# Vision transformer with routed experts: the first two row tiles fetched early and completed by one-hot products

### What does this kernel compute?

```python
score = softmax(xf @ Wg + bg); gate = max(score); idx = argmax(score)
pos   = rank of the token among those of its expert      # a cumulative sum of one-hot rows
keep  = pos < cap                                        # cap = 76
buf   = zeros((16, cap, 256)).at[idx, pos].add(where(keep, xf, 0))
hid   = relu(einsum('ecd,edh->ech', buf, W1) + b1)       # 256 -> 1024
y     = einsum('ech,ehd->ecd', hid, W2) + b2             # 1024 -> 256
out   = where(keep, y[idx, pos] * gate, 0);  h = h + out
```

### What does the change do?

Row tiles 0 and 2 (passes 0 and 1) are no longer loaded after all scatters to be transposed. Their normalized rows are loaded once the first six token tiles are scattered ("xl"), before the other four scatters; for token tiles 6 to 9 ScalarE makes one-hot rows over the first 256 slots ("hot"), and TensorE adds the transposed rows of these tokens and the transposed loaded tiles in PSUM (`Xp`, in the banks of `Op` and `PTp`). The 29 dummy products are gone. VectorE waits for the sum of exponents before it finishes a slot, so that a scatter waits for one semaphore. The late part's residual in each group of three passes comes after the hidden rows of that part. The residual and other columns of all tiles are still loaded after all scatters, in another order on SP. All values in `GOAL`, and so possibly the order of all work, are new.

```diff
+SENT = 6
-GOAL = {"exp": 51.8, "z": -33.6, "xs": 71.5, ...}
+GOAL = {"exp": -150.7, "z": -1535.9, "xs": 86.6, ..., "xl": -3241.9, "hot": 547.4}
-        "pool": {..., "scat": 1.9},
+        "pool": {..., "scat": 1.35},
 # needs()
+        step("dve", "cnt", 0, t, ("pe", "cnt", 0, t), ("act", "exp", 0, t))
+        step("pool", "scat", 0, t, ("act", "exp", 0, t), ("dve", "cnt", 0, t), ("sp", "xl", 0, 0) if t >= SENT else ("sp", "z", 0, PIECES - 1))
+        if t >= SENT:
+            step("act", "hot", 0, t, ("dve", "cnt", 0, t))
+            step("pe", "hot", 0, t, ("act", "hot", 0, t), ...)
+    step("sp", "xl", 0, 0, ("pool", "scat", 0, SENT - 1), ("pe", "s", 1, PAIRS - 1))
 # SP
+                if kind == "xl":
+                    sp.wait_ge(s_full, 2 * PAIRS)
+                    sp.wait_ge(scattered, 16 * SENT)
+                    for p in range(2):
+                        sp.dma_start(xe[:, pair_tile(p), DIM:2 * DIM], xbuf[128 * p:128 * p + 128, DIM:2 * DIM]).then_inc(xn_here, 16)
 ...
-            for t in range(0, XTILES, 2):
+            sp.wait_ge(pair_turned, 2)
+            for t in (4, 0, 2, 6, 8, 10):
                 sp.dma_start(xe[:, t, :], xbuf[128 * xrow[t]:128 * xrow[t] + 128, :]).then_inc(xe_loaded[t], 16)
 # GpSimd
+                    if n == 0:
+                        pool.wait_ge(l_zero, 16 * PIECES)
                     pool.wait_ge(slots_ready, n + 1)
-                    pool.wait_ge(se_ready, n + 1)
-                    pool.wait_ge(l_zero, 16 * PIECES)
+                    if n >= SENT:
+                        pool.wait_ge(xn_here, 32)
                     eng.indirect_dma_start(out=xbuf, ...)
 # TensorE
+                elif kind == "hot":
+                    if n == SENT:
+                        pe.wait_ge(on_ready, 2 * PAIRS)
+                        pe.wait_ge(pt_ready, 2 * PAIRS)
+                    pe.wait_ge(hot_ready, n - SENT + 1)
+                    r = rows(n)
+                    if n == TILES - 1:
+                        pe.wait_ge(xn_here, 32)
+                    for p in range(2):
+                        if n == TILES - 1:
+                            for kc in range(KC):
+                                mm(Xp[p][:, kc * 128:(kc + 1) * 128], xe[:, pair_tile(p), DIM + kc * 128:DIM + kc * 128 + 128], ident, is_transpose=True,
+                                   start=False, stop=False, skip_group_check=True)
+                        for kc in range(KC):
+                            ins = mm(Xp[p][:, kc * 128:(kc + 1) * 128], xnd[0:r, n, kc * 128:kc * 128 + 128], hot[0:r, n - SENT, p * 128:(p + 1) * 128],
+                                     start=n == SENT and kc == 0, stop=n == TILES - 1, skip_group_check=True)
+                        if n == TILES - 1:
+                            ins.then_inc(pair_turned, 1)
 ...
-            pe.wait_ge(p_ready, 2 * PAIRS)
-            for n in range(29):
-                mm(Sp[:, n % 2, 0:128], ones[:, :], ident[:, :], start=True, stop=True)
             for use in last_uses:
                 emptied(pe, use)
-            turn(Yp[0], pair_tile(0)).then_inc(pair_turned, 1)
-            first_half(0)
-            turn(Yp[1], pair_tile(1)).then_inc(pair_turned, 1)
-            turn(Yp[0], late_tile(0)).then_inc(late_turned, 1)
             for g in range(EXP // 4):
-                if g:
-                    first_half(3 * g)
+                first_half(3 * g)
                 first_half(3 * g + 1)
+                if g == 0:
+                    turn(Yp[0], late_tile(0)).then_inc(late_turned, 1)
                 turn_hidden(3 * g)
 # ScalarE
+                elif kind == "hot":
+                    ...
+                    act.wait_ge(slotf_ready, n - SENT + 1)
+                    link(eng.activation(hot[0:r, n - SENT, :], slotrow[0:r, :], ACT.Abs, scale=-1.0, bias=slotf[0:r, n:n + 1]))
+                    eng.activation(hot[0:r, n - SENT, :], hot[0:r, n - SENT, :], ACT.Relu, scale=-1.0, bias=1.0).then_inc(hot_ready, 1)
 ...
+            for p in range(2):
+                act.wait_ge(pair_turned, p + 1)
+                take_pair(Xp[p], p, 1)
             act.wait_ge(scattered, 16 * TILES)
             for t in range(1, XTILES, 2):
                 act.dma_start(xe[:, t, :], ...)
 # VectorE, "cnt"
+                    dve.wait_ge(se_ready, n + 1)
                     link(eng.tensor_scalar(late[0:r, :], ...))
+                    if n >= SENT:
+                        eng.scalar_tensor_tensor(out=slotf[0:r, n:n + 1], ...).then_inc(slotf_ready, 1)
+                        dve.wait_ge(slotf_ready, n - SENT + 1)
+                        eng.tensor_copy(sloti[0:r, n:n + 1], slotf[0:r, n:n + 1]).then_inc(slots_ready, 1)
 ...
-                for part in range(3):
+                for part in range(2):
                     residual(3 * g + part)
                 result(3 * g)
                 hidden(3 * g + 2)
+                residual(3 * g + 2)
                 result(3 * g + 1)
                 result(3 * g + 2)
```

More of the change, by code:

```diff
@@ L109, in constants @@
     turn = (np.arange(SEQ - 1 + TROWS)[None, :] % SEQ == np.arange(SEQ)[:, None]).astype(np.float32)
-    return {"k_turn": turn, "k_tab": tab, "k_mask": mask.astype(mybir.dt.np(BF16)), "k_empty": empty.reshape(128, -1)}
+    return {"k_slot": np.arange(2 * 128, dtype=np.float32)[None, :], "k_turn": turn, "k_tab": tab, "k_mask": mask.astype(mybir.dt.np(BF16)), "k_empty": empty.reshape(128, -1)}
 def score_order(w):
@@ L211 @@
 PAIR, TILE, LAYER, EAGER = 6.86, 7.45, 114.2, 1000
-GOAL = {"exp": 51.8, "z": -33.6, "xs": 71.5, "tabs": -496.4, "cs": -850.2, "bs": -901.3, "asum": 179.0, "qs": -23.1, "fB": 377.8,
[4 rows of a table removed]
+GOAL = {"exp": -150.7, "z": -1535.9, "xs": 86.6, "tabs": -2423.8, "cs": -3716.3, "bs": -1293.9, "asum": 325.2, "qs": 28.8, "fB": 74.4,
[4 rows of a table added]
 COST = {"pe": {"tb": 1.6, "cs": 0.5, "bs": 4.3, "qs": 0.3, "fB": 1.75, "fW": 1.75, "bo": 0.9, "tok": 2.6, "lnt": 0.23, "qk": 3.47, "v": 0.88, "s0": 0.68, "s1": 0.58,
-               "pt": 0.53, "pv": 0.56, "ot": 0.19, "proj": 0.88, "ffn": 0.88, "log": 0.54, "cnt": 0.16},
+               "pt": 0.53, "pv": 0.56, "ot": 0.19, "proj": 0.88, "ffn": 0.88, "log": 0.54, "cnt": 0.16, "hot": 0.9},
         "dve": {"cw": 2.9, "cs": 2.75, "bs": 0.45, "qs": 0.6, "qz": 1.38, "wo": 1.8, "bo": 0.36, "tok": 1.1, "tokn": 1.03, "lns": 0.58, "s": 1.55,
                 "pv": 0.66, "proj": 0.45, "ffn": 0.36, "ffnr": 0.46, "log": 0.85, "cnt": 0.93},
-        "pool": {"tabs": 6.0, "xs": 0.85, "tok": 1.13, "lns": 1.22, "km": 1.2, "lnx": 0.75, "scat": 1.9},
-        "act": {"xs": 2.14, "asum": 2.2, "lnx": 0.52, "fB": 0.5, "fW": 0.5, "lnt": 0.27, "qk0": 0.95, "qk1": 2.0, "v": 0.3, "s": 0.63, "pt": 0.46, "ot": 0.2, "ffn": 0.33, "log": 0.25, "exp": 0.65},
-        "sp": {"v": 6.78, "a1": 0.8, "z": 0.6, "w": 0.7, "b2": 3.4}}
+        "pool": {"tabs": 6.0, "xs": 0.85, "tok": 1.13, "lns": 1.22, "km": 1.2, "lnx": 0.75, "scat": 1.35},
+        "act": {"xs": 2.14, "asum": 2.2, "lnx": 0.52, "fB": 0.5, "fW": 0.5, "lnt": 0.27, "qk0": 0.95, "qk1": 2.0, "v": 0.3, "s": 0.63, "pt": 0.46, "ot": 0.2, "ffn": 0.33, "log": 0.25, "exp": 0.65, "hot": 0.85},
+        "sp": {"v": 6.78, "a1": 0.8, "z": 0.6, "w": 0.7, "b2": 3.4, "xl": 5.0}}
 MODE, SWITCH = {"s": 1, "pv": 2}, 0.09
@@ L309, in needs @@
         step("pe", "cnt", 0, t, ("dve", "log", 0, t))
-        step("dve", "cnt", 0, t, ("pe", "cnt", 0, t))
-        step("pool", "scat", 0, t, ("act", "exp", 0, t), ("dve", "cnt", 0, t), ("sp", "z", 0, PIECES - 1))
+        step("dve", "cnt", 0, t, ("pe", "cnt", 0, t), ("act", "exp", 0, t))
+        step("pool", "scat", 0, t, ("act", "exp", 0, t), ("dve", "cnt", 0, t), ("sp", "xl", 0, 0) if t >= SENT else ("sp", "z", 0, PIECES - 1))
+        if t >= SENT:
+            step("act", "hot", 0, t, ("dve", "cnt", 0, t))
+            step("pe", "hot", 0, t, ("act", "hot", 0, t), *([("dve", "pv", 1, PAIRS - 1), ("act", "pt", 1, PAIRS - 1)] if t == SENT else []), *([("sp", "xl", 0, 0)] if t == TILES - 1 else []))
     step("sp", "a1", 0, 0)
+    step("sp", "xl", 0, 0, ("pool", "scat", 0, SENT - 1), ("pe", "s", 1, PAIRS - 1))
     for x in range(PIECES):
@@ L348, in wanted @@
         return GOAL["wo"]
-    if kind in ("cs", "bs", "asum", "qs", "fB", "fW", "wo", "bo", "tabs"):
+    if kind in ("cs", "bs", "asum", "qs", "fB", "fW", "wo", "bo", "tabs", "xl"):
         return GOAL[kind]
@@ L371, in wanted @@
         return GOAL[kind] + PAIR * (TILE_IMGS * n // 2) + LAYER * l
-    if kind in ("proj", "ffn", "ffnr", "log", "exp", "cnt", "scat"):
-        return GOAL[kind] + PAIR * last_pair(n) + LAYER * (l or kind in ("log", "exp", "cnt", "scat"))
+    if kind in ("proj", "ffn", "ffnr", "log", "exp", "cnt", "scat", "hot"):
+        return GOAL[kind] + PAIR * last_pair(n) + LAYER * (l or kind in ("log", "exp", "cnt", "scat", "hot"))
     return GOAL[kind] + PAIR * n + LAYER * l
@@ L585, in tower @@
         idx = sb("idx", [128, XTILES], U32)
```

(48 more changed lines are left out.)

### What did one profiled run look like?

One profiled execution on the slowest core, in us unless ns is written; L12 is line 12 of the kernel. 1 busy time (PEld: TensorE's weight loads), 2 busy tenths in 40 slices (PEclk: granted clock), 3 DMA queues, 4 the chain that ended last, 5 costly groups with the idle time before them and its releaser, 6 DMA issues.

```text
span 338.2 us, 8858 instructions
## 1 busy us (share of the span) xinstructions
PE 318.2 (94%) x3244; PEld 230.8 (68%) x3244; DVE 195.9 (58%) x532; ACT 171.4 (51%) x485; POOL 132.1 (39%) x245
## 2 busy tenths in 40 slices
PE   4997999999999999999999999788999999999993
PEld 3785778788897888888888788584464464464461
DVE  4356999748358967765956999821252351351350
ACT  0949945575546676666665576611450450450440
POOL 2147787724325874556644553640003012012012
PEclk9899999999999999999999999969999999999999
DMA  6999900000000051430013417939999998974300
GB/s 226 409 391 415 428 35 20 23 21 23 17 25 13 21 164 53 166 117 24 18 40 83 176 52 261 378 108 363 385 391 389 349 397 323 347 288 151 108 10 13
DMA packets 38234, 61.05 MB, mean 181 GB/s; under 512 B 10591, under 2 KB 29000, under 8 KB 37840
## 3 DMA queue, kind: packets, MB, share of 16 engines
q1 hardware_dynamic: 33912, 51.14, 43.0%
q10 hardware_dynamic: 2632, 7.10, 5.5%
q0 software_dynamic: 1648, 2.24, 2.0%
HBM read 54.21 MB, written 8.48 MB: 185 GB/s over the span
## 4 chain that ended last, share of the span: by engine, by line
PE 76%; DVE 10%; issue 4%; POOL 4%; DMA 3%; ACT 1%; DVEq 0%; POOLq 0%
PE bank L1108 13%; PE bank L1075 13%; PE bank L961 9%; PE bank L1014 5%; PE bank L991 5%; PE bank L1001 4%; PE bank L972 4%; PE bank L1086 4%; PE bank L1030 3%; PE bank L1037 3%; PE bank L946 3%; PE bank L937 2%; PE bank L1020 2%; DVE st L1308 2%; PE bank L895 2%
## 5 line engine op out<-in xcount | busy, mean ns | idle before, releaser
L862 POOL DMA_INDIRECT out<-mid,idx x12 | 11.7, 976 | 97.6 <-DVE mid L1497 97.6
L843 POOL TENSOR_TENSOR mid<-mid,tab 128x608 f32<-128x608 f32 x32 | 38.3, 1203 | 28.1 <-PE bank L991 21.1
L1108 PE MATMUL bank<-early,mid 128*64 128x256 f32 (+1 forms) x448 | 43.7, 381 | 0.0
L1271 ACT ACTIVATE mid<-bank,cols 128x64 f32<-128x64 f32 (+1 forms) x128 | 25.8, 331 | 25.1 <-PE bank L1086 25.1
L1075 PE MATMUL bank<-early,mid 128*64 128x512 f32 (+1 forms) x192 | 36.2, 596 | 0.7 <-ACT mid L1254 0.7
L1108 PEld LDWEIGHTS bank<-early,mid 128*64 128x64 f32 (+1 forms) x448 | 25.3, 123 | 15.8 <-issue 2.9
L1401 DVE TENSOR_REDUCE mx<-bank 102x16 f32<-102x608 f32 x32 | 25.2, 787 | 18.3 <-PE bank L991 18.1
L961 PE MATMUL bank<-xnT,attn 128*128 128x256 f32 (+1 forms) x160 | 34.8, 371 | 0.7 <-DVE attn L1349 0.7
L961 PEld LDWEIGHTS bank<-xnT,attn 128*128 128x128 f32 x160 | 29.0, 190 | 4.3 <-issue 1.3
L828 POOL TENSOR_TENSOR rs<-rs,mhalf 128x1 f32<-128x1 f32 (+2 forms) x50 | 29.5, 591 | 4.2
L937 PE MATMUL bank<-early 128*128 128x256 f32 (+2 forms) x120 | 28.1, 395 | 0.0
(11 more groups left out here) (161 smaller groups left out, 630.0 us busy)
## 6 DMA issues: line engine op xcount, KB each, us to landing
early<-in_w SPq DMA_DIRECT2D x52, 512.0 KB, 7.8
expert_in<-k_empty SPq DMA_DIRECT2D x6, 514.0 KB, 26.2
early<-in_xf SPq DMA_DIRECT2D x4, 768.0 KB, 16.8
early<-in_xt ACTq DMA_DIRECT2D x4, 768.0 KB, 22.6
xnT<-in_w SPq DMA_DIRECT2D x4, 512.0 KB, 7.9
tokens<-in_w SPq DMA_DIRECT2D x4, 512.0 KB, 8.6
attn<-in_w SPq DMA_DIRECT2D x4, 512.0 KB, 8.6
mid<-expert_in SPq DMA_DIRECT2D x6, 257.0 KB, 6.1
```

What stands on the lines that cost most here:

```text
L843: eng.tensor_tensor(km[:, n % 2], bc(kT[:, :, n * PCOLS:(n + 1) * PCOLS], 2, 4), bc(bc(quarterm[:, :], 2, PCOLS), 1, KC), ALU.mult).then_i ...
L1108: ins = mm(Yp[m % 2][a * width:(a + 1) * width, 0:DIM], hT[:, m % 2, c, a * width:(a + 1) * width], w2s[e % W2_SLOTS][:, c, :], start=c == ...
L1271: ins = eng.activation(hT[:, m % 2, c, a * width:(a + 1) * width], Tp[0][:, c * 128 + a * width:c * 128 + (a + 1) * width], ACT.Relu, bias ...
```

### How fast was the old version?

| what | value |
|---|---|
| median of three runs | 338.93 us |
| the profiled execution's own time / its span | 340.15 / 338.2 us |
| mean granted TensorE clock | 0.984 |
| TensorE busy | 318.2 us (94%) |
| VectorE, ScalarE, GpSimd busy | 195.9, 171.4, 132.1 us |
| the chain that ended last, by engine | PE 76%, DVE 10%, issue 4%, POOL 4%, DMA 3%, ACT 1% |
| L1194, one activation of 128x256 on ScalarE | 600 ns (mean of 30) |
| DMA busy share, 210 to 220 / 220 to 230 / 230 to 300 us | 1.03 / 0.46 / about 1.0 |
| TensorE busy in 216 to 222 us | 2.80 of 6.00 us |

### Faster or slower?

The edit cost 0.71% of the run time.

The changed kernel takes 342.43 us (median of seven runs, 340.45 to 343.85) against 338.93 us of the kernel before: 1.0071 times as long, 95% interval 1.0040 to 1.0102. The two medians lie 3.5 us apart; the ratio, which has the interval, is used throughout, and applied to 338.93 us it says 2.4 us more.

What follows compares the result with a forecast made beforehand. The prediction took one chain of waits, last routing result through scatter and load to the first expert product, as the bound: start 5.9 us earlier, less 1 to 1.5 for the clock, 4.8 saved, 4.5 kept, giving 334.4 us (330.5 to 338.5).

Steps and rivals of the forecast that it cites:

- What bounds the stretch: Around the experts' start: kernel waits for the chain last routing result (223.20), scatter, row-tile load, first product (231.52), not TensorE's arithmetic.
- The forecast for the hidden rows: After the two first halves: hidden transposes, at 239.66 before, come near 234.8, so 4.8 us saved.
- a little: Ahead of the experts: loss by the reordered work, named only in the slow scenario, without a size of its own.
- the weight stream has little slack: Expert stage: reason to keep 4.5 us of the 4.8 us saved.
- The first product was forecast at 225.6: After 223.20: activations, eight half-clock products (about 0.8 us) and a copy (about 0.4); first product 5.9 us earlier than 231.52.
- The clock was charged 1 to 1.5 us for the missing dummies: First two halves: without dummies the clock rises 2 to 3 us after the start, costing 1 to 1.5 us more.
- The strongest way to the other side: Early fetch queues behind weights, lands at 228 or later, holds scatters and first product: about 342 us; slower by over 1%: 0.09.

### Why was the prediction wrong?

Forecast were 334.4 us, 330.5 to 338.5, since the experts would start 5.9 us sooner, 4.8 us of it would be left after the first two passes, and 4.5 us at the end. Measured were 342.43 us, by the ratio 2.4 us slower than before. The main cause is the new order of all work: the kernel before with the new order alone took 342.90 us, 3.8 us more. The second, nearly as large, is a new wait for weights, which ate almost all that the early row tiles gained. With both taken away the change gains 2.9 us (336.54 us), still less than the 4.5 us forecast.

Two marks leave the differing start of the executions out: the first and the last of VectorE's 32 reductions of attention. By them it reads like this (profiles; us):

| kernel | first to last reduction | last reduction to first product of experts 4 to 7 | last reduction to end | first reduction to end | ratio of measured times |
|---|---|---|---|---|---|
| before | 151.95 | 53.5 | 134.0 | 285.9 | 1 |
| before, new order | 153.75 | 55.4 | 135.9 | 289.6 | 1.0111 |
| changed | 153.92 | 50.7 | 135.5 | 289.4 | 1.0071 |
| changed, W2 of experts 4 and 5 loaded later | 153.90 | 50.8 | 131.8 | 285.7 | 1.0013 |
| changed, old order, W2 loaded later | 151.79 | 50.3 | 131.3 | 283.1 | 0.9916 |

- **What bounds the stretch** (the chain from the last slot over scatter and load to the first product): right in its mechanism, and its size only in part. Between the two kernels in the new order, the change brought the transposes of the first hidden rows 5.2 us forward and the second group 55.4 - 50.7 = 4.6 us; in the old order (with W2 later) it was 4.6 and 53.5 - 50.3 = 3.2 us. The forecast for the hidden rows was 4.8 us. That it was met there is partly luck: the first product came only 4.4 us (new order) or 3.8 us (old) sooner in place of 5.9, but the clock cost nothing where 1 to 1.5 us were charged. In the old order TensorE then waited 1.1 us for a row tile of the second group, for which the sum had no term.
- **The order was taken as neutral.** This is the step that failed most. The prediction let the reordered work lose "a little" only in its scenario for the other side, and its sum has no term for it. Alone it cost 3.8 us; with the change and the moved W2 in place it cost 3.3 us (ratios 1.0013 and 0.9916). Of the 3.8 us, 1.8 lie between the first and the last reduction of attention, where TensorE stood idle for 2.3 us from 180 to 200 us in place of 1.0, and 1.9 lie behind, since the last scatters come later. Which of the new order's changes does this was not tried.
- **The weights were priced at 0.3 us** ("the weight stream has little slack"). They cost about 4 us in the profile of the changed kernel: TensorE waited 2.3 us for W1 of experts 6 and 7, and the product behind the wait took 5.35 us in place of 3.60, at a granted clock of 0.66 from 260 to 265 us. Full speed is 2.4 GHz and the lower level 1.2. The engine had stood idle for 2.3 us just before; the granted clock was still 1.00 then, and 0.50 from about 261 to 264 us, when the product ran. Moving 2 MB of W2 (of experts 4 and 5) behind the W1 of 6 and 7 took 3.7 us off the changed kernel behind the last reduction (in measured times 0.6%, about 2 us, from a ratio of 1.0071 to 1.0013, with intervals of 0.3% each way; why that step is smaller stays open); the same move in the kernel before changed nothing (1.0006). The Trainium skill ("TensorE: Matmul & The Clock Gate", section "What's actually happening") describes the reduced clock as the default, from which activity releases the array; the slow product right behind an idle stretch (5.35 us in place of 3.60) agrees.
- **Why the weights were late was not in the sum.** An earlier start of TensorE makes the demand earlier; the supply became later. The last scatter landed at 230.92 instead of 227.15, and only then does SP issue the row tiles and the weights. Two things moved it: the last slot came 21.6 us behind the last reduction in place of 19.0, 1.1 us of it by the new order (20.1 with the order alone), the rest as one-hot products at half clock ran ahead of the last counts; and the landing took 3.77 us in place of 2.81, in a stretch that the result's stores and three weight loads now filled. These had been pushed there by SP's wait for the sixth scatter: the stores start at 218.48 in place of 208.59, and the DMA share from 212 to 216 fell from 1.02 to 0.19. With the new order alone, which has no such wait, they start at 207.22, the share is 0.95 there, and the last scatter lands in 2.81 us. The Trainium skill ("DMA: Bandwidth & Descriptors", section "Anatomy of one DMA — SWDGE (gpsimd) path") says that the DMA engines don't wait on semaphores themselves, as the wait happens on the issuing sequencer before dispatch; the hole in the DMA share behind SP's wait agrees. With the counts of the last tiles put ahead of all one-hot products the last scatter was issued 1.1 us sooner and landed 0.7 us later all the same (342.91 us), so the order of counts alone doesn't cure it. That the stores and weight loads are what delays the scatter was not tried by itself.
- **The first product was forecast at 225.6 and started at 228.7.** From the last slot to the first product about 2.4 us were forecast and 3.2 measured (225.53 to 228.73); most of the miss is the late slot, at 225.53 in place of 223.20 (both are starts of the instruction that writes it, 0.2 us before it is ready).
- **The clock was charged 1 to 1.5 us for the missing dummies.** That was wrong the other way. The one-hot products kept TensorE busy in all of 222 to 228 us, the granted clock was 0.78 at 226 to 228 us and 1.00 from 228 on, and the two first halves took 7.0 us, full speed.
- **The strongest way to the other side** (the early fetch queues behind the weights and lands at 228 or later, 342 us) named the right time by the wrong mechanism, which is luck: the fetch was issued at 216.12 and landed in 2.2 us.
- **The later residual** (of the late part, behind its hidden rows) carried no price in the prediction. With it put back ahead of them the kernel took 347.45 us, 1.6% more than the changed one: the last bias block landed only at 257 us, VectorE stood at it, and TensorE waited 5.3 us.

### What carries over to other kernels?

When a change lets one engine start earlier, ask at once who feeds it next and whether that supply moves too; look for the next transfer with a deadline, and put what is needed first ahead of it in the queue. A wait put into an engine that issues DMAs in order delays all that stands behind it, here the result's stores and three weight loads. And a new schedule for the whole kernel is a change of its own: run the old kernel in the new order before crediting or blaming the rest.

### What did the runs show of the hardware?

- Most issues by SP of a 512 KB load took 0.43 to 0.71 us, but three, between 236 and 247 us with a DMA share of about 1.05, took 4.65, 2.17 and 2.55 us: in the changed kernel SP's issues became part of the chain of waits for 17.5 us, from 230.94 to 248.47. Others took 0.43 us at the same share, so the share alone doesn't tell which ones are held.
- The last indirect scatter took 2.81 us to land where the DMA share around its issue was 0.10 to 0.23 (kernel before), and 3.77 and 5.57 us where the share around its issue was 0.85 and 0.77 to 1.07 (changed kernel, and the same with the counts first). In both slower cases the share had fallen below 0.4 before it landed.
- The first 50 us of one program varied by 2.0 us between profiled executions in the new order: the first attention reduction started at 49.8 to 50.0 or at 51.8 us. The two profiles at 51.8 have a granted clock of 0.76 to 0.90 somewhere between 10 and 20 us, the other three of that order 1.00. Which of the two causes the other was not tried.
